# Twelve shared tiles of an expert network run as four rounds with the weights as the stationary operand

### What is the reference?

```python
h = concat([tok(x), txt], axis=1)                  # 32 x 48 x 256
h = h + attn(layernorm(h), ...)
xf = layernorm(h).reshape(-1, 256)                 # 1536 x 256
h_shared = gelu(xf @ shared_w1 + shared_b1) @ shared_w2 + shared_b2      # 256 -> 1024 -> 256
routing = softmax(xf @ router_w + router_b)        # 8 experts
sel_w, sel_idx = top_k(routing, 2); sel_w = sel_w / (sum(sel_w) + 1e-9)
residual = 0
for e in range(8):
    y = gelu(xf @ exp_w1[e] + exp_b1[e]) @ exp_w2[e] + exp_b2[e]
    residual = residual + combine[:, e:e + 1] * y
out = h + h_shared + residual
```

### What was edited?

The shared network is no longer run by tiles. Each of the four rounds of three tiles keeps the transposed input that the router uses (`xf_t`), split into two parts (`tx`). The first product takes the weights as the stationary operand and 384 token columns as the moving one, so the hidden values come out with the hidden index on the partitions; gelu reads them from PSUM with the bias as a per-partition operand (`b1c`), and the second product takes them as the stationary operand without another transpose. Rounds 0 and 1 stand ahead of the sorted tiles, mixed with the end of the attention and the routing; rounds 2 and 3 stand behind them. The stores and loads of the shared tiles (`own`) go away. `xn` and `xn_t` move to another place in memory, `w_t` and `o_t` share space with the gelu output of odd rounds. The splits of the input of rounds 0 and 1 stand inside the attention, those of rounds 2 and 3 at the beginning of the sorted tiles. Gathered rows of rounds 2 and 3 are added first.

```diff
+        L1_BANK = ((1, 2, 3), (0, 1), (6, 7), (0, 1))
+        Y_BANK = ((2, 3), (6, 7), (2, 3), (6, 7))
...
+            def tx_high(i):
+                act.wait_ge(S["xf_put"], R_TILES * (i + 1))
+                reach(act, S["t_l1"], KF * (i - 1))
+                s.copy(tx[:, i % 2, 0].rearrange("p n k c -> p (n k c)"),
+                       xf_t[:, i % 2].rearrange("p n k c -> p (n k c)")).then_inc(S["tx_hi"], 1)
...
+            def gelu_shared(q, f):
+
+                act.wait_ge(S["t_l1"], KF * q + f + 1)
+                reach(act, S["t_low"], KF * (q - 1))
+                s.activation(g_of[q % 2][:, f], l1_bank(q, f), ACT.Gelu, bias=b1c[:, f:f + 1])\
+                    .then_inc(S["t_put"], 1)
+
+            def high(q, f):
+
+                m = KF * q + f
+                act.wait_ge(S["t_put"], m + 1)
+                reach(act, S["t_l2"], m - TURNS + 1)
+                s.copy(t_hi[:, m % TURNS], g_of[q % 2][:, f]).then_inc(S["t_high"], 1)
...
-            x_evac(0)
+            act.wait_ge(S["b1c_loaded"], 16)
+            gelu_shared(0, 0)
+            gelu_shared(0, 1)
             for n in range(R_TILES):
                 ffn_input(ROUNDS - 2, n)
+            gelu_shared(0, 2)
+            gelu_shared(0, 3)
             router_exp(ROUNDS - 2)
+            gelu_shared(0, 4)
             for n in range(R_TILES):
                 ffn_input(ROUNDS - 1, n)
+            gelu_shared(0, 5)
+            gelu_shared(0, 6)
+            gelu_shared(0, 7)
+            router_exp(ROUNDS - 1)
+            act.wait_ge(S["wo_mm"], R_TILES * ROUNDS)
+            for f in range(KF):
+                high(0, f)
+                gelu_shared(1, f)
...
+            def low(q, f):
+
+                m = KF * q + f
+                dve.wait_ge(S["t_high"], m + 1)
+                e.tensor_tensor(t_lo[:, m % TURNS], g_of[q % 2][:, f], t_hi[:, m % TURNS].bitcast(F32), ALU.subtract)\
+                    .then_inc(S["t_low"], 1)
...
+            low(0, 0)
+            slots(last)
+            low(0, 1)
+            places()
+            low(0, 2)
+            tables()
+            low(0, 3)
+            gates(last)
...
+            for f in range(KF):
+                low(2, f)
+                if f > 1:
+                    combine(f - 2)
+            low(3, 0)
+            shared_out(2)
+            for f in range(1, KF):
+                low(3, f)
+                if f % 2:
+                    combine(KF - 2 + f // 2)
+            shared_out(3)
+            for n in range(KF + 2, TILES):
+                combine(n)
...
+            def shared1(q, f):
+
+                s_, banks = SHARED_SLOT[q], L1_BANK[q]
+                if f == 0:
+                    pe.wait_ge(S["w1_ready"], 1 if q < 2 else ORDERS)
+                    pe.wait_ge(S["tx_lo"], q + 1)
+                if q == 0 and f >= len(banks):
+                    pe.wait_ge(S["t_put"], f - len(banks) + 1)
+                elif q > 0:
+                    pe.wait_ge(S["t_put"], KF * q + max(f - len(banks) + 1, 0))
+                dst = ps[:, banks[f % len(banks)], 0:R_TOK]
+                for k in range(KD):
+                    at = W1_AT + FF * k + P * f
+                    w_hi = ring[:, s_, at:at + P]
+                    w_lo = ring[:, s_, at + SPLIT:at + SPLIT + P]
+                    for c, (w_part, x_part) in enumerate(((w_lo, 0), (w_hi, 1), (w_hi, 0))):
+                        last = t_.matmul(dst, w_part, tx[:, q % 2, x_part, :, k, :], start=(k, c) == (0, 0),
+                                         stop=(k, c) == (KD - 1, 2))
+                last.then_inc(S["t_l1"], 1)
+
+            def shared2(q, f):
...
+                for n in range(R_TILES):
+                    tok = slice(P * n, P * (n + 1))
+                    for c, (h_part, w_part) in enumerate(((t_hi, w_lo), (t_lo, w_hi), (t_hi, w_hi))):
+
+                        last = t_.matmul(y_of(q, n), h_part[:, b, tok], w_part,
...
             rank(last - 2)
+            shared1(0, 0)
             for n in range(R_TILES):
                 output(last, n)
-            x_transpose(0, 0, 0, first=True)
+            shared1(0, 1)
             for n in range(R_TILES):
                 transpose_xf(last - 1, n)
-            pe.wait_ge(S["rank_read"], last - 1)
-            layer1(0, need_of(0))
+            shared1(0, 2)
             route(last - 1)
+            shared1(0, 3)
+            shared1(0, 4)
             for n in range(R_TILES):
                 transpose_xf(last, n)
+            shared1(0, 5)
+            route(last)
+            shared1(0, 6)
...
+            for f in range(KF):
+                shared2(0, f)
+                if f + 2 < KF:
+                    shared1(1, f + 2)
...
+                shared2(1, f)
+            pe.wait_ge(S["t_put"], 2 * KF)
+            layer1(0, need_of(0))
...
             layer1(t, need_of(t))
+            layer2(t - 2)
             h_transpose(t - 1)
...
+            shared1(2, 0)
+            layer2(t - 1)
             h_transpose(t)
+            shared1(2, 1)
             layer2(t)
+            for f in range(2, KF):
+                shared1(2, f)
+            pe.wait_ge(S["hp_ready"], 2 * SLOT_TILES)
+            shared1(3, 0)
+            shared1(3, 1)
+            for f in range(KF):
+                shared2(2, f)
+                if f + 2 < KF:
+                    shared1(3, f + 2)
+            for f in range(KF):
+                shared2(3, f)
```

More of the change, by code:

```diff
@@ L60 @@
 ZEROINGS = 24
+R_FF = R_TOK
+TURNS = 3
 def reach(engine, sem, n):
@@ L254, in xn_puts, with y_of @@
             return KD * ((R_TILES + 1) * i + (n + 1 if n else 0))
-        GROUPS = ([], [0, 1], [2, 3, 4], [5, 6, 7], [8, 9], [10], [11])
         RANK_AT = 64
[L260 to L263, removed]
+        RANK_BANK = (7, 0, 4, 5)
+        GATHERED = (6, 7, 8, 9, 10, 11, 0, 1, 2, 3, 4, 5)
+        STORED = (6, 7, 8, 0, 1, 2, 3, 9, 10, 11, 4, 5)
+        L1_BANK = ((1, 2, 3), (0, 1), (6, 7), (0, 1))
+        Y_BANK = ((2, 3), (6, 7), (2, 3), (6, 7))
+        SHARED_SLOT = (1, 1, ORDERS % RING, ORDERS % RING)
+        def y_of(q, n):
+            return ps[:, Y_BANK[q][n // 2], D * (n % 2):D * (n % 2 + 1)]
         def third(buf, n, t):
             return buf[:, n % 2, STARTS[t]:STARTS[t] + QUAD * WIDTHS[t]].rearrange("p (b k) -> p b k", b=QUAD)
[L269 to L275, removed]
         TOK_ROOTS = (0, 1, 4, 2, 5, 3, 6, 7)
@@ L385, in _ @@
                     n = 2 * pair + AHEAD + c
-                    load(FIRST + n, (FIRST + AHEAD + c) % 2, rows_t, sorted_row(n))
+                    load(n, (AHEAD + c) % 2)
                     store(n - AHEAD)
[L388 to L394, removed]
+            for n in range(SLOT_TILES - AHEAD, SLOT_TILES):
+                store(n)
+            for j in STORED:
+                if j < 2 * R_TILES:
+                    sp.wait_ge(S["added"], GATHERED.index(j) + 1)
+                else:
+                    sp.wait_ge(S["t_out"], j + 1)
                 sp.dma_start(tile_rows(out, j), h[:, j, :]).then_inc(S["out_stored"], 16)
@@ L444, in tell_weights @@
             def tell_weights(o, layer):
-                pool.wait_ge((b1_loaded, b2_loaded)[layer][o % RING], 16 * (o // RING + 1))
+                if 0 < o < ORDERS - 1:
+                    n = o // RING + (layer if o % RING == 0 else 1)
+                    pool.wait_ge((b1_loaded, b2_loaded)[layer][o % RING], 16 * n)
+                elif o == 0 and layer == 1:
+                    pool.wait_ge(b2_loaded[0], 16)
                 pool.sem_inc((S["w1_ready"], S["w2_ready"])[layer], 1)
@@ L480, in _ @@
                 load_raw(0, layer)
-            for o in range(RING):
-                for layer in range(2):
-                    load_bias(o, layer)
+            load_bias(0, 1)
+            for layer in range(2):
+                load_bias(1, layer)
             def head_bias(i):
@@ L573, in _ @@
                                 .then_inc(S["pad_set"], 1)
-                        load_bias(o, layer)
+                        if o + 1 < ORDERS:
+                            load_bias(o, layer)
                     split_layer(o, layer)
@@ L580, in _ @@
             pool.wait_ge(S["y_stored"], 16 * SLOT_TILES)
-            for n, j in enumerate(COMBINED):
-                reach(pool, S["combined"], n + 1 - YR_BUFS)
+            for n, j in enumerate(GATHERED):
+                reach(pool, S["added"], n + 1 - YR_BUFS)
                 for c in range(TOP):
@@ L698, in _ @@
                         turned(2)
+                    if i > 1 and u == 0:
+                        tx_high(i - 2)
                     if i > 1 and u == 1:
@@ L732, in gelu @@
                         .then_inc(S["gelu"], 1)
[L734 removed]
+            act.wait_ge(S["b1c_loaded"], 16)
+            gelu_shared(0, 0)
+            gelu_shared(0, 1)
             for n in range(R_TILES):
                 ffn_input(ROUNDS - 2, n)
+            gelu_shared(0, 2)
+            gelu_shared(0, 3)
             router_exp(ROUNDS - 2)
```

(154 more changed lines are left out.)

205 lines of the change are left out of this document (84 added, 121 removed).

### Where does the old version spend its time?

One profiled execution on the slowest core, in us unless ns is written; L12 is line 12 of the kernel. 1 busy time (PEld: TensorE's weight loads), 2 busy tenths in 40 slices (PEclk: granted clock), 3 DMA queues, 4 the chain that ended last, 5 costly groups with the idle time before them and its releaser, 6 DMA issues.

```text
span 467.1 us, 13804 instructions
## 1 busy us (share of the span) xinstructions
PE 422.5 (90%) x4508; PEld 364.6 (78%) x4509; DVE 300.3 (64%) x824; ACT 170.4 (36%) x370; POOL 245.2 (53%) x236
## 2 busy tenths in 40 slices
PE   3787796978887988999999999999999999999995
PEld 2556474666675767999898899989989998998885
DVE  5684959698798889755544544554454455446784
ACT  2144434444353142333432433343243334323340
POOL 2340314144133687999899987979725600005760
PEclk9899996897999889999999999999999999999999
DMA  7646525244241157354556546465442111113452
GB/s 254 184 148 239 183 93 182 91 147 165 91 149 49 54 193 250 88 192 150 171 183 233 168 147 208 135 225 174 156 128 86 45 45 34 45 34 91 132 154 64
DMA packets 41846, 64.88 MB, mean 139 GB/s; under 512 B 4753, under 2 KB 33041, under 8 KB 41809
## 3 DMA queue, kind: packets, MB, share of 16 engines
q0 software_dynamic: 9664, 33.82, 22.2%
q1 hardware_dynamic: 30720, 30.03, 20.0%
q10 hardware_dynamic: 1424, 0.51, 0.4%
HBM read 41.41 MB, written 22.94 MB: 138 GB/s over the span
## 4 chain that ended last, share of the span: by engine, by line
PE 72%; DVE 17%; issue 4%; ACT 3%; DMA 2%; ACTq 1%; POOL 0%; DVEq 0%
PE ps L1502 50%; PE ps L1531 7%; PE ps L1293 3%; PE ps L1325 3%; DVE pr L861 2%; DMA rw<-in_rw 2%; PE ps L1493 2%; PE ps L1256 2%; PE ps L1308 2%; PE ps L1387 1%; PE ps L1417 1%; DVE lg L844 1%; DVE mx L841 1%; DVE bn L805 1%; DVE sm L853 1%
## 5 line engine op out<-in xcount | busy, mean ns | idle before, releaser
L1502 PE MATMUL ps<-ring,h_hi 128*128 (+1 forms) x672 | 131.3, 288 | 0.0
L1502 PE MATMUL ps<-ring,x_hi 128*128 (+1 forms) x344 | 120.1, 410 | 2.3 <-DVE x_lo L1088 1.9
L1502 PEld LDWEIGHTS ps<-ring,h_hi 128*128 128x128 f32 x672 | 106.0, 188 | 0.1
L431 POOL TENSOR_TENSOR ring<-raw,ring 128x1024 fp32r<-128x1024 f32 x40 | 96.0, 2399 | 3.2
L1502 PE MATMUL ps<-ring,h_lo 128*128 (+1 forms) x336 | 94.4, 281 | 0.0
L722 ACT CAST h_hi<-ps 128x512 fp32r<-128x512 f32 x84 | 45.1, 589 | 119.2 <-PE ps L1531 119.1
L1502 PEld LDWEIGHTS ps<-ring,x_hi 128*128 128x128 f32 x344 | 65.4, 190 | 17.0 <-issue 2.7
L1098 DVE TENSOR_TENSOR hp<-ps,b1s 128x512 f32<-128x512 f32 x86 | 58.5, 690 | 27.7 <-ACT hg L731 18.0
L1502 PE MATMUL ps<-ring,x_lo 128*128 (+1 forms) x172 | 68.2, 397 | 0.0
L1106 DVE TENSOR_TENSOR h_lo<-ps,h_hi 128x512 fp32r<-128x512 f32 x84 | 54.0, 685 | 16.4 <-ACT h_hi L722 16.3
L1502 PEld LDWEIGHTS ps<-ring,h_lo 128*128 128x128 f32 x336 | 64.0, 190 | 0.0
(11 more groups left out here) (146 smaller groups left out, 549.4 us busy)
## 6 DMA issues: line engine op xcount, KB each, us to landing
raw<-in_exp_w POOLq DMA_DIRECT2D x16, 1024.0 KB, 6.0
rows<-zero SPq DMA_DIRECT2D x24, 512.0 KB, 5.1
raw<-in_shared_w POOLq DMA_DIRECT2D x4, 1024.0 KB, 5.9
b1s<-in_exp_b POOLq DMA_DIRECT2D x8, 512.0 KB, 6.7
xs<-rows SPq DMA_DIRECT2D x31, 128.0 KB, 2.1
ys<-y SPq DMA_DIRECT2D x31, 128.0 KB, 1.7
px<-in_patches SPq DMA_DIRECT2D x4, 384.0 KB, 6.1
own<-xf SPq DMA_DIRECT2D x4, 384.0 KB, 6.5
```

Of the source, the lines that this page charges most:

```text
L431: g.tensor_tensor(dst(SPLIT), piece, dst(0).bitcast(F32), ALU.subtract).then_inc(S["w_lo"], 1)
L1502: ins = t_.matmul(dst, x_part[:, k, :], w_part, start=(k, c) == (0, 0), stop=(k, c) == (chunks - 1, 2))
```

### What were the times without the change?

| | |
|---|---|
| median of three runs | 472.06 us (470.77 to 473.42) |
| the profiled execution | 469.11 us, span 467.1 us |
| TensorE (PE) busy | 422.5 us (90%) |
| weight loads (PEld) busy | 364.6 us (78%) |
| VectorE (DVE) busy | 300.3 us (64%) |
| ScalarE (ACT) busy | 170.4 us (36%) |
| GpSimd (POOL) busy | 245.2 us (53%) |
| chain that ended last | PE 72%, DVE 17%, issue 4%, ACT 3%, DMA 2% |
| granted TensorE clock, mean | 0.967 |

### Did it help?

The edit cost 1.8% of the run time.

The changed kernel takes 478.24 us (median of 12 runs, 474.81 to 483.64); the kernel before, run beside it, 472.98 us (12 runs, 465.32 to 475.24). The ratio is 1.0184, 95% interval 1.0132 to 1.0236: the change makes the kernel slower, by 1.8%. Some executions of one and the same kernel run up to a few per cent slower than the rest, so every ratio here compares only the faster group of executions of both kernels and is not the quotient of the medians. The profiled execution spans 474.2 us, 7.1 more than before.

The account below looks back on a forecast made before the run. TensorE was taken to bound the kernel wherever the tiles run. Saved streaming -12.8, filled idle time -5, pipeline and attention losses +5 and the end +2 gave -11 us: 461 us, range 455 to 470.

Parts of the forecast that it names:

- The step that failed: Input splits inside the attention, on a VectorE busy 10.18 of 12 us: about 2 us of the 5 us taken back.
- The gain that was forecast: Shared network on TensorE: a round takes 17.1 us in place of three tiles' 20.3; four rounds save 12.8 us.
- The filling of TensorE's idle time: Before the loop, first-layer work of rounds 0 and 1 fills perhaps 5 of the 7.9 us TensorE idles.
- The end: Behind the last sorted tile, 30 us of gathers meet some 32 us of shared work; 2 us charged.
- The rival: Before sorted tiles, round 0's splits queue behind routing, gelus behind exponentials: start 10 us later, about 475 us; slower 0.08.

### Why was the prediction wrong?

The change was forecast to make the kernel 11 us faster, at 461 us; it made it slower, 478.2 against 473.0 us by the medians (ratio 1.018, 1.013 to 1.024).

**The main cause is a wait, put into VectorE's order in the attention.** The change splits the router's input into two parts at the first of the four units of attention rounds 2 and 3 (rounds and units count from 0): ScalarE copies the high part, VectorE subtracts. ScalarE's copy stands behind a step that waits for TensorE; VectorE, which had been running one unit ahead, now waits for that copy before it goes on with the next unit. In the changed kernel it stood idle for 7.8 us at the two places, the two steps around them took 8.7 us more, and the attention grew from 111.7 to 121.0 us. The kernel before with these splits added and nothing else took 478.25 us against 471.82 beside it (ratio 1.0215, 1.011 to 1.032), with the attention at 121.4 us: as much as the whole slowdown. How much of this is the wait itself and how much TensorE's granted clock was not separated: at the second of the two steps it stood at 0.50 from 142 to 150 us, where in the kernel before it was back at 0.90 from 142 to 144.

**The step that failed**: "the splits inside the attention fall on a VectorE that is busy ... (about 2 us)". I priced the two instructions, which by themselves take 0.96 us each, and not the semaphore between ScalarE and VectorE; in place of 2 us the two steps cost 8.7. One of the two subtractions also ran beside a split of GpSimd's and took 2.99 us. The order of both engines stood in the full diff, and that ScalarE's copy comes behind a step that waits for TensorE could be read there. The stretch that I took for VectorE's load (145 to 157 us) was also not where the splits stand.

**The gain that was forecast was there.** A round of three tiles was put at 17.1 us instead of 20.3, for 12.8 us in all; it took 16.9, and TensorE's busy time fell from 422.5 to 411.3 us. From the point where the first layers of six tiles (or the two rounds in their place) are done and the next tile begins to TensorE's last matmul the kernel became 9.5 us shorter, in part because two second layers moved ahead of that point. The gain was given away ahead of it and behind it.

**The filling of TensorE's idle time did not come.** Of 7.9 idle us between attention and loop I gave the new work 5. The stretch from the last probabilities of the attention to that point grew instead, from 54.5 to 57.4 us, and TensorE's idle time in it from 6.8 to 10.5. Here VectorE's additions and subtractions with both operands in SBUF ran beside GpSimd's splits of the first expert's weights, and they stretched each other: the low parts of the hidden values took up to 2.73 us instead of 0.55, the bias addition ahead of the second sorted tile 2.56 instead of 1.75. With GpSimd's splits of the first two experts left out, all of these were short and the kernel took 474.2 us, 4.0 less (ratio 1.013, 1.002 to 1.024; alone not clear of the noise). The trace agrees with the Trainium skill, "SBUF — State Buffer", section "Who interferes with whom", by which a VectorE instruction with two SBUF inputs contends with a GpSimd instruction that reads SBUF, and one with at most one SBUF input, outside the two-port modes, does not: with the first operand in PSUM the same subtraction took at most 0.56 us while GpSimd's splits ran.

Mending one such instruction alone showed little: with round 1's low parts read from PSUM the kernel took 477.2 us, as the bias addition (3.96 us) and round 0's last two low parts (4.04 together) then met the splits. Moving the input's subtraction one unit later shortened the attention by 4.7 us, but the kernel took 481.7 us, and more of VectorE's later work met GpSimd (the bias addition 3.08 us instead of 1.75). With round 1's low parts read from PSUM besides, it took 475.2 us. With GpSimd's splits out of the way instead, the gain arrived: 469.1 us, ratio 0.991 (0.983 to 0.999), against 1.029 (1.019 to 1.039) with them.

**The end was charged 2 us and cost 6.** Behind TensorE's last matmul the kernel before needs 5.2 us, the changed one 11.3. The last gathered rows land 2.9 us after TensorE's end, then come four additions (1.9 us), and the last stores take 6.5 us more instead of 3.7. With half of the gathers this stretch was 9.7 us, so the wait for the rows is some 1.6 us of it (the other runs with all gathers needed 11.3 to 12.7). That the rest comes from six stores issued behind TensorE's last matmul, which the kernel before had spread out, is read from the trace and was not tried.

**The rival** that I named for a slower kernel, "the first sorted tile starts some 10 us later than now; the gathers then slide and set the end, at about 475 us", came near: the first sorted tile begins at 213.7 us instead of 196.3, with six tiles' worth of shared work ahead of it instead of five; the same amount of work is reached 10.6 us later (213.7 against 203.1 us), and the gathers are on the chain to the end. But I gave it 0.08, and for another reason, low parts of round 0 queueing behind the routing; 7.6 of the 10.6 us were lost by the end of the attention. That its time came near is luck.

What stays open: with both causes out of the way the kernel is still some 8 us above the forecast (469.1 against 461). About 4 are the end; that most of the rest is the idle time that was not filled is an estimate. The routing's last choice comes 25.9 us after the last probabilities instead of 21.9, with gelu and exponential now alternating on ScalarE (three table loads of 1.28 us between them on the way there); no run took that alone.

### What carries over to other kernels?

A short instruction put into an in-order engine costs its wait besides its length: look at what the producer does just before it, and at how far ahead the consumer was running. Where the producer is behind, the consumer's half of a hand-over can stand one unit later, as it did here in the attention. When a change gives VectorE work with both operands in SBUF, look at what GpSimd does at that time; a stretched instruction that is mended alone can hand the collision to the next one.

### What did the runs show of the hardware that was not expected?

- VectorE and GpSimd stretch each other: a 128x384 subtraction from SBUF went from 0.55 to 2.73 us, a 128x768 subtraction from 0.96 to 2.99, a 128x1536 addition from 1.75 to 3.96, and GpSimd's 128x1024 subtraction from 2.40 to 3.77. With one operand in PSUM the subtraction stayed at 0.55 us under the same splits.
- After VectorE's wait of 4.39 us, in which TensorE ran out of work, TensorE's granted clock was 0.50 for the next 5 us, so the transposes and scores that followed ran at the 1.2 GHz level: the six transposes of probabilities of the next unit took 1.53 us instead of 0.66 one step earlier in the same trace. That the idle time alone brings the clock down is not shown: in the kernel before it fell to 0.66 at the same step (138 to 143 us) with TensorE busy all the time.
